# Two graph layers on one core: the linear step's products set singly between the products of one adjacency chunk

### Which function is being tuned?

```python
# layer 0
h = einsum('ni,oi->no', x, W0) + b0
x = layernorm(x + adj @ h)
# layer 1
deg = adj.sum(axis=1)
dis = (deg + 1e-8) ** -0.5
a_norm = dis[:, None] * adj * dis[None, :]
x = layernorm(x + (a_norm @ x) @ W1.T + b1)
```

### What does the change do?

The 24 linear products of row g - 1 are no longer issued as a block between chunk 0 and chunk 1 of row g. Each now follows one of the 24 adjacency products of chunk 1. The order of the terms, the columns and the weights within the linear step is the same, and so is the order within chunk 1. The waits that stood ahead of the block now stand behind the first adjacency product of chunk 1, and the wait for `gath_lo` ahead of the third linear product. Rows 1 and 8 keep the block; rows 2 to 7 and 9 to 15 are woven.

```diff
+                def linear_product(g, layer, n):
+                    b, h, term = n // (3 * FH), n // 3 % FH, n % 3
+                    columns = slice(h * WIDE + b * P, h * WIDE + (b + 1) * P)
+                    gath, w = ((gath_hi, w_hi), (gath_hi, w_lo), (gath_lo, w_hi))[term]
+                    if n == 0:
+                        pe.wait_ge(lin_read, IB * g)
+                        pe.wait_ge(gath_hi_ready, g + 1)
+                    if n == 2:
+                        pe.wait_ge(gath_lo_ready, g + 1)
+                    last = nc.tensor.matmul(lin[:, b, :], gath[:, columns], half(w, layer, h, F),
+                                            start=(h == 0 and term == 0), stop=(h == FH - 1 and term == 2))
+                    if h == FH - 1 and term == 2:
+                        last.then_inc(lin_ready, 1)
+
+                def chunk_and_linear(g, parity, layer):
+                    k = 1
+                    pe.wait_ge(hi_ready, CH * g + k + 1)
+                    for j in range(JB):
+                        for h in range(FH):
+                            product(parity, h, k, j, feat_hi, adj_hi)
+                            linear_product(g - 1, layer, j * FH + h)
+                    for j in range(JB):
+                        for h in range(FH):
+                            last = product(parity, h, k, j, feat_lo, adj_hi)
+                            if j == JB - 1 and h == FH - 1:
+                                last.then_inc(hi_used, 1)
+                            linear_product(g - 1, layer, FH * JB + j * FH + h)
+                    pe.wait_ge(lo_ready, CH * g + k + 1)
+                    for j in range(JB):
+                        for h in range(FH):
+                            last = product(parity, h, k, j, feat_hi, adj_lo)
+                            if j == JB - 1 and h == FH - 1:
+                                last.then_inc(chunk_used, 1)
+                            linear_product(g - 1, layer, 2 * FH * JB + j * FH + h)
+
-                def row(g, parity, layer):
+                def row(g, parity, layer, woven=True):
                     chunk(g, parity, 0)
-                    finish(g - 1, layer)
-                    for k in range(1, CH):
+                    if woven:
+                        chunk_and_linear(g, parity, layer)
+                    else:
+                        finish(g - 1, layer)
+                        chunk(g, parity, 1)
+                    for k in range(2, CH):
                         chunk(g, parity, k)
...
-                row(1, 1, 0)
+                row(1, 1, 0, woven=False)
...
-                row(ROWS, 0, 0)
+                row(ROWS, 0, 0, woven=False)
...
                 chunk(g, 1, 0)
-                finish(g - 1, 1)
-                for k in range(1, CH - 1):
+                chunk_and_linear(g, 1, 1)
+                for k in range(2, CH - 1):
                     chunk(g, 1, k)
```

### What does the profiler show before the change?

The page is one execution under the profiler, slowest core; times in us unless marked ns, Lnnn a source line. Parts: engine busy times, 40 slices in busy tenths (PEclk is TensorE's granted clock), DMA queues, the critical chain, the costliest instruction groups (busy, mean ns, idle before and its releaser), DMA issues.

```text
span 758.2 us, 9391 instructions
## 1 busy us (share of the span) xinstructions
PE 746.3 (98%) x3478; PEld 626.0 (83%) x3478; DVE 558.3 (74%) x592; ACT 324.9 (43%) x293; POOL 0.2 (0%) x4
## 2 busy tenths in 40 slices
PE   6999999999999999999999999999999999999997
PEld 5888888888888888888888888888888888888886
DVE  6999999898998989999799554735646455454545
ACT  5643634424353343533576344353442434434352
POOL 0000000000000000000000000000000000000000
PEclk9999999999999999999999999999999999999999
DMA  8944545545454464545556546465454645555420
GB/s 302 392 179 174 216 158 205 193 167 198 170 186 167 169 218 167 174 159 195 193 194 245 216 153 220 167 214 202 166 194 173 242 166 181 179 217 198 166 91 29
DMA packets 34228, 143.95 MB, mean 190 GB/s; under 512 B 8352, under 2 KB 16672, under 8 KB 18080
## 3 DMA queue, kind: packets, MB, share of 16 engines
q1 hardware_dynamic: 34064, 143.54, 52.6%
q10 hardware_dynamic: 144, 0.13, 0.1%
HBM read 139.40 MB, written 4.26 MB: 189 GB/s over the span
## 4 chain that ended last, share of the span: by engine, by line
PE 98%; DMA 1%; DVE 0%; ACT 0%; SPq 0%; issue 0%
PE gathered L652 92%; PE lin L681 6%; PE gathered L750 1%; DMA raw<-adj_t 1%; DVE stats L604 0%; DVE summed L598 0%; ACT adj_hi L319 0%; ACT done L373 0%; ACT root L368 0%; DVE done L644 0%; ACT feat_hi L318 0%; SPq L228 0%; ACT deg_part L382 0%; DVE rstd L612 0%; DVE mean_var L608 0%
## 5 line engine op out<-in xcount | busy, mean ns | idle before, releaser
L399 DVE TENSOR_TENSOR adj_lo<-raw,adj_hi 128x2048 fp32r<-128x2048 f32 x126 | 288.5, 2290 | 145.7 <-ACT adj_hi L271 144.3
L271 ACT CAST adj_hi<-raw 128x2048 fp32r<-128x2048 f32 x126 | 241.6, 1917 | 315.9 <-PE gathered L652 290.3
L652 PE MATMUL gathered<-adj_hi,feat_hi 128*128 128x512 f32 x1016 | 253.7, 391 | 6.6 <-ACT adj_hi L319 6.6
L652 PE MATMUL gathered<-adj_hi,feat_lo 128*128 128x512 f32 x1016 | 252.8, 390 | 0.0
L652 PE MATMUL gathered<-adj_lo,feat_hi 128*128 128x512 f32 x1016 | 252.8, 390 | 0.0
L652 PEld LDWEIGHTS gathered<-adj_hi,feat_hi 128*128 128x128 f32 x1016 | 190.5, 189 | 45.5 <-ACT adj_hi L319 6.6
L652 PEld LDWEIGHTS gathered<-adj_hi,feat_lo 128*128 128x128 f32 x1016 | 191.4, 188 | 39.9
L652 PEld LDWEIGHTS gathered<-adj_lo,feat_hi 128*128 128x128 f32 x1016 | 191.3, 188 | 39.8
L412 DVE TENSOR_TENSOR deg_acc<-deg_acc,raw 128x2048 f32<-128x2048 f32 x48 | 109.7, 2285 | 0.0
L278 ACT CAST gath_hi<-gathered 128x1024 fp32r (+1 forms) x15 | 15.3, 1017 | 82.4 <-PE gathered L652 82.4
L447 DVE TENSOR_TENSOR gath_lo<-gathered,gath_hi 128x1024 fp32r<-128x1024 f32 x15 | 18.1, 1209 | 34.5 <-ACT gath_hi L278 34.5
(11 more groups left out here) (58 smaller groups left out, 179.6 us busy)
## 6 DMA issues: line engine op xcount, KB each, us to landing
raw<-adj_t SPq DMA_DIRECT2D x126, 1024.0 KB, 4.8
out<-done SPq DMA_DIRECT2D x7, 512.0 KB, 3.6
rows<-x SPq DMA_DIRECT2D x6, 512.0 KB, 9.6
raw<-adj_t SPq DMA_DIRECT2D x8, 256.0 KB, 5.1
rows<-x SPq DMA_DIRECT2D x8, 128.0 KB, 4.3
done<-w_t SPq DMA_DIRECT2D x1, 512.0 KB, 12.2
deg_four<-deg_turned SPq DMA_DIRECT2D x32, 2.0 KB, 1.8
out<-done SPq DMA_DIRECT2D x3, 128.0 KB, 1.7
```

The source lines that it names most:

```text
L271: nc.scalar.copy(adj_hi[:, k % SPLIT, :], raw[:, k % RAW, :]).then_inc(hi_ready, 1)
L399: nc.vector.tensor_tensor(adj_lo[:, k % SPLIT, :], raw[:, k % RAW, :], adj_hi[:, k % SPLIT, :].bitcast(F32), ALU.subtract).then_inc(lo_rea ...
L652: return nc.tensor.matmul(half(gathered, parity, h, WIDE), half(feat, k * JB + j, h, P), half(adjacency, k % SPLIT, j, WIDE), start=start, ...
```

### What were the times without the change?

| | |
|---|---|
| median of three runs | 760.21 us (759.57 to 760.59) |
| the profiled execution's own time | 759.96 us |
| its span | 758.2 us |
| TensorE products (PE) | 746.3 us busy, 98%, 3478 instructions |
| TensorE weight loads (PEld) | 626.0 us busy, 83%, 3478 instructions |
| VectorE (DVE) | 558.3 us busy, 74% |
| ScalarE (ACT) | 324.9 us busy, 43% |
| granted TensorE clock, mean | 0.999 of full speed |

### What did the forecast say?

TensorE was taken to set the end; with pairs costing 0.346 us woven as apart and nothing removed, no time was added or saved: 760.5 us, range 758.8 to 768.6.

### Faster or slower?

The edit hardly moved the run time (+0.24%).

The kernel became slower by a quarter of a per cent: 761.74 us (median of 20 runs, 761.22 to 762.85) against 759.92 us (20 runs, 759.24 to 761.13) for the kernel before; the ratio is 1.0024, with a 95% interval of 1.0017 to 1.003. The forecast of 760.5 us missed by 1.2 us; the measured time lies inside the stated range.

A forecast was written before the change was run, and what follows sets the result against it.

The forecast's parts named there:

- prediction of no change: Whole kernel: 760.5 us; chances 0.52 within 0.2%, 0.13 faster and 0.35 slower by more than that.
- TensorE bounds the kernel: Whole kernel: TensorE sets the end, its two kinds of product holding 92% and 6% of the chain of waits.
- nothing is removed: TensorE's work: the same 3478 products remain; work only moves, in 13 of 16 rows.
- there are no new waits: Woven rows: none seen; first two linear blocks would end at 109.04 us, and VectorE took them at 110.04.
- a pair costs the same woven as apart: Woven chunk 1: one adjacency and one linear product take 0.226 + 0.120 = 0.346 us, weight loads already hidden.
- the strongest way to slower: Long product after short: 0.027 us lost per change, 13 x 23 x 0.027 = 8 us, 768.3 us; slower by over 0.2%: 0.35.
- The distance of the long products in their own stream: Adjacency products on TensorE: a group of eight takes 1.81 us, so 0.226 us each.

### Why the prediction of no change was nearly right, and which term was mis-sized

**The main cause.** The kernel is slower by 1.82 us (761.74 against 759.92 us, ratio 1.0024, interval 1.0017 to 1.003) because TensorE loses time where products of 512 columns and of 256 alternate. In a plain stream the long ones stand 226.7 ns apart and the short ones 120.0; alternating, a pair takes 353.3 ns instead of 346.7. A row had one such change to short products and back before, and has 24 now. Its length went from 46.42 to 46.56 us, and 13 woven rows x 0.14 us are the 1.82 us. With the linear products widened to 512 columns and still woven singly, the excess over the plain sum was zero; with all terms reading the same operands it was unchanged; with the linear block put back and adjacency products cut into halves instead, a pair of a long and a short product took 353 ns as well; with three linear products behind every three adjacency ones the row took 46.48 us and the kernel 760.94 us, against 760.16 us for the kernel before. So it is the change of length, and neither the operands nor the destination of the products.

**That TensorE bounds the kernel, and that nothing is removed**, was right. Its work holds 96% of the chain after, with the same 3478 products, at a granted clock of 0.999 before and after.

**That there are no new waits** was right for TensorE, whose list of waits has nothing in the woven rows, and wrong for VectorE. The prediction compared one row, of the first layer, where the first half of `lin` was ready (by its estimate at 109.04 us) before VectorE took it (110.04). In the second layer VectorE took it 2.55 us behind the start of the linear step, earlier than the weave can deliver it, and there it now waits 14.1 us in seven rows. That this cost nothing, with rows of both layers 46.56 us long, was luck as far as the prediction goes: it had not looked at that layer.

**That a pair costs the same woven as apart** is the step that failed: "a pair of one adjacency and one linear product should cost 0.226 + 0.120 = 0.346 us woven, as it does apart". It cost 353.3 ns, 6.7 ns more; 24 x 6.7 = 0.16 us a row, where the block had cost 0.02. The term was off by 2%. The time moved by 0.24%, just over the 0.2% up to which the forecast spoke of no change.

**That the strongest way to slower was a loss where long products follow short ones** was right in kind. The group of eight long products behind the block took 1.84 us instead of 1.81, and that goes with the change of length rather than with the wait at the chunk's start: alternating products with no wait between them lose as well. Its size did not carry over. The estimate charged each of the 23 added changes the 27 ns seen behind the block, 8 us in all; woven singly a change costs 6.7 ns, and the kernel lost 1.8 us in all. The 27 ns were what a run of 24 short products leaves to be paid; net of what the first short product gains at the run's start (113 instead of 120 ns), the block's excess is 20 ns. Counted in the same way a run of three costs 10 ns and a single one 6.7. A boundary between two unbroken streams was taken for the price of every change, though only one kind of boundary was in the trace.

**The distance of the long products in their own stream**, from which the pair was added up, held in every run: 226.7 ns. The Trainium skill, "TensorE: Matmul & The Clock Gate", section "Back-to-back issue gap", holds that the spacing in a stream of weight loads and matmuls is set by both, and gives a sustained figure of about 131 ns for 512 columns. The trace here does not agree with that figure: loads and products of 512 columns stand 226.7 ns apart in every plain stream of this kernel at the full granted clock, and the measurement decides.

**What stays open.** Which part of TensorE pays for a change of length. That the next weights have too little time to load beside a short product was tried, with 384 columns for the short ones, and did not hold: the cost stayed at 6.7 ns a pair, taken over an estimated 173.3 ns for 384 columns alone. Why the cost grows with the length of a run, less than in proportion, was not tried, nor why a block followed by 16 alternating pairs costs 0.16 us a row instead of the 0.13 that the two cost apart.

### What carries over to other kernels?

On a TensorE-bound kernel such as this one, weaving short matmuls singly among long ones hides nothing when the weight loads are already hidden. Read the distance between the starts of each kind in its own stream; if two distances already add up to the row, the weave has nothing to win, and here it lost 2% of the woven stretch. Where products of other lengths must be placed somewhere, keep them in one run (0.02 us a row here, against 0.16 singly), or give them the same number of columns as their neighbours if the work has that many; columns added only to match cost far more than they save (793.29 us here). A price read at one boundary of a long run is not the price of other patterns: the 27 ns read here were four times too high for single products of 256 columns, and too low for single ones of 128 (47 ns).

### What did the runs show of the hardware?

- Streams of fp32r products with a weight load each ran at 226.7 ns for 512 columns and 120.0 ns for 256, so 106.7 ns for 256 columns and 13.3 ns on top for a product of either length. On that line 384 columns would take 173.3 ns, an estimate, and the run with 384 columns woven among 512 fits it: 173.3 + 226.7 + 6.7 = 406.7 ns a pair.
- What a short product costs is not all paid at its place. Behind the block of 24, the next five long products took 27 ns more than five plain ones, and behind a block followed by 16 alternating pairs the next group of eight took 1.87 us instead of 1.81.
- The distances repeat every three pairs when 512 and 256 columns alternate (long to short 232, 241 and 236 ns), also among adjacency products and their halves, whose operands repeat their order every two pairs. A pattern in the trace that has the program's period need not come from the program.
- Products of 128 columns woven among those of 512 made a pair take 340 ns, 47 ns over the sum of 226.7 and an estimated 66.7, where 256 and 384 columns cost 6.7 ns. The long product's record grew from 0.39 to 0.44 us. The Trainium skill, "TensorE: Matmul & The Clock Gate", section "LDWEIGHTS (loading the stationary operand)", gives a weight load as its columns divided by 1.2, by estimate 106.7 ns for 128 columns, more than the 53 ns that such a product's columns take by the line above. The trace does not show that figure, since the loads' records are 188 to 191 ns long and overlap; no run here isolates whether the load is the limit.
